# Another order of the stages in a software-pipelined loop over graphs, with stages that may belong to one turn later

**Profile.** One profiled execution on the slowest core, in us unless ns is written; L12 is line 12 of the kernel. 1 busy time (PEld: TensorE's weight loads), 2 busy tenths in 40 slices (PEclk: granted clock), 3 DMA queues, 4 the chain that ended last, 5 costly groups with the idle time before them and its releaser, 6 DMA issues. The chain is left out here.

```text
span 1375.6 us, 34967 instructions
## 1 busy us (share of the span) xinstructions
PE 1173.3 (85%) x10705; PEld 899.9 (65%) x10705; DVE 947.4 (69%) x3723; ACT 559.2 (41%) x1899; POOL 354.6 (26%) x379
## 2 busy tenths in 40 slices
PE   5589999999999999999999989657888888888886
PEld 2368778778778778778778777535555555555554
DVE  1476797797797797797797786336666666666665
ACT  0244454355355454454444444323333333333333
POOL 1143433334333343343343343100000000000000
PEclk9999999999999999999999999979999999999999
DMA  8100011001001001001001000000000000000000
GB/s 266 63 31 1 6 35 39 8 30 38 8 30 38 13 25 38 20 18 38 28 11 38 23 1 24 24 20 18 20 19 19 19 17 17 19 19 19 19 17 14
DMA packets 52502, 39.62 MB, mean 29 GB/s; under 512 B 5096, under 2 KB 49260, under 8 KB 52461
## 3 DMA queue, kind: packets, MB, share of 16 engines
q1 hardware_dynamic: 46564, 30.95, 7.5%
q10 hardware_dynamic: 5896, 8.15, 1.9%
HBM read 30.70 MB, written 8.39 MB: 28 GB/s over the span
## 5 line engine op out<-in xcount | busy, mean ns | idle before, releaser
L1696 PEld LDWEIGHTS bank<-h_parts,v_rec 128*128 128x128 bf16 x3840 | 130.0, 96 | 187.8 <-DVE h_parts L1569 178.0
L1696 PE MATMUL bank<-h_parts,v_rec 128*128 128x32 f16 x3840 | 164.7, 178 | 90.2 <-DVE h_parts L1569 89.9
L1678 PE MATMUL bank<-v_rec 128*128 128x384 bf16 x759 | 165.5, 327 | 0.0
L1279 PEld LDWEIGHTS bank<-statesT,w_in 128*128 128x128 f32 x1152 | 132.4, 192 | 15.9 <-DVE skip L763 13.8
L1279 PE MATMUL bank<-statesT,w_in 128*128 128x128 f32 x1152 | 140.4, 278 | 1.2 <-DVE skip L763 1.2
L1641 POOL TENSOR_TENSOR rstd<-var,root 128x1 f32<-128x1 f32 x64 | 34.6, 541 | 412.9 <-DVE var L1536 412.9
L1614 ACT ACTIVATE factor<-bank 128x32 f32<-128x32 f32 x256 | 51.2, 200 | 210.2 <-PE bank L1696 210.2
L1563 DVE TENSOR_TENSOR_SCAN cell<-factor,addend 128x64 f32<-128x64 f32 x256 | 74.6, 291 | 86.1 <-ACT addend L1616 72.3
L1113 POOL TENSOR_TENSOR shares<-expo,ssum 128x512 f32<-128x512 f32 x64 | 71.8, 1132 | 150.7 <-DVE ssum L662 150.7
L1569 DVE TENSOR_TENSOR h_parts<-o_gate,tanh_c 128x32 f16<-128x32 f32 x256 | 49.2, 192 | 76.0 <-ACT tanh_c L1620 76.0
L1670 PE MATMUL bank<-rowsT,u_rec 128*128 128x128 f32 x384 | 91.2, 321 | 0.4 <-ACT rowsT L1608 0.4
(11 more groups left out here) (227 smaller groups left out, 2635.5 us busy)
## 6 DMA issues: line engine op xcount, KB each, us to landing
adj_a<-in_adj SPq DMA_DIRECT2D x16, 512.0 KB, 3.7
adj_t<-in_adj SPq DMA_DIRECT2D x16, 512.0 KB, 4.5
x_scratch<-X SPq DMA_DIRECT2D x32, 128.0 KB, 1.9
x_in<-x_scratch SPq DMA_DIRECT2D x64, 64.0 KB, 1.8
out<-x_out SPq DMA_DIRECT2D x64, 64.0 KB
w_in<-in_in_wT ACTq DMA_DIRECT2D x1, 2336.0 KB, 14.1
w_out<-in_hy_out_wT ACTq DMA_DIRECT2D x1, 1024.0 KB, 11.6
consts<-in_consts SPq DMA_DIRECT2D x1, 352.0 KB
```

The costliest lines, as they stand in the source:

```text
L1279: last = T.matmul(psum[:, (j % KT) * 128:(j % KT + 1) * 128], w["in"][:, k, j * 128:(j + 1) * 128], statesT[:, k, :], start=(k == 0), stop ...
L1678: T.matmul(bank[6][:, C:4 * C], w["v"][:, 0, 0:F], w["v"][:, n, :], start=True, stop=True)
L1696: last = T.matmul(gates[q % 2][g][:, k * B:(k + 1) * B], w["v"][:, share, g * F:(g + 1) * F], h_parts[:, part, :], start=False, stop=True, ...
```

**Timings so far.**

- median of 3 runs: 1377.93 us (1376.58 to 1378.8)
- the profiled execution's own time: 1377.48 us
- its span: 1375.6 us
- TensorE (PE) busy: 1173.3 us, 85%
- VectorE (DVE) busy: 947.4 us, 69%
- ScalarE (ACT) busy: 559.2 us, 41%
- GpSimd (POOL) busy: 354.6 us, 26%
- chain that ended last: DVE 12%, PE 10%, ACT 8%, issue 4% of the span
- gated, first to third of three turns: 311.7 us to 414.5 us, so about 51.4 us a turn

**Reference program.**

```python
x = x + gnn(layernorm(x), adj)     # relu(x@W_upd + (adj^T @ (x@W_msg)) / degree + bias)
x = x + ffn(layernorm(x))          # below
x = x + att(layernorm(x), adj)     # elu(x@W_1 + softmax(mask(leaky_relu(logits))) @ x @ W_2)
x = x + recurrence(layernorm(x))   # sigmoid/tanh gates, step by step over the 256 tokens

def ffn(x):
    fx = x @ W_fx.T + b_fx; xm = x @ W_x.T + b_x             # 8 heads x 64
    sw = softmax((xm @ W_slice.T + b_slice) / temp)          # slc: shares of 64 slices
    st = einsum('bhnc,bhng->bhgc', fx, sw) / (sw.sum(2) + 1e-5)[..., None]
    ot = hydra(st)     # hyd: project, conv, silu, scan both ways, gate, rms norm, project
    return einsum('bhgc,bhng->bhnc', ot, sw) @ out_w.T + out_b
```

**Patch.** The tables of four engines get another order, and a stage written with "+" runs for the pair of one turn earlier: it belongs to the turn after its phase's own. So the list now begins with the tail of the turn before. Five turns are unrolled ahead of the loop in place of four, and four behind it in place of three (SyncE keeps its own). The layer statistics of slc and att get an empty instruction behind their wait. No stage's computation changes.

```diff
--- before.py
+++ after.py
@@ -143,40 +143,40 @@
 }
 
 
-ORDER = {engine: [tuple(stage.split(".")) for stage in stages.split()] for engine, stages in {
+ORDER = {engine: [(*stage.rstrip("+").split("."), int(stage.endswith("+"))) for stage in stages.split()] for engine, stages in {
     "sync": """
         gnn.stats att.stats att.add""",
     "tensor": """
-        hyd.project_bc hyd.project_x slc.norm gnn.norm att.norm slc.logits0 att.bilinear att.values0
-        gnn.hidden0 slc.logits1 att.values1 gnn.hidden1 hyd.decay_bw slc.logits2 att.logits0 hyd.cb
-        hyd.transpose att.logits1 gnn.messages0 hyd.decay_fw slc.logits3 hyd.project_z slc.pooled0
-        gnn.messages1 att.weights0 att.weights1 hyd.y att.out hyd.out hyd.squares slc.pooled1 hyd.token_rows
-        slc.states hyd.add slc.statesT slc.sharesT""",
+        hyd.out+ hyd.squares+ slc.pooled1+ hyd.token_rows+ slc.states+ hyd.add+ slc.statesT+ slc.sharesT+
+        hyd.project_bc slc.norm att.norm hyd.project_x slc.logits0 gnn.norm att.bilinear slc.logits1 gnn.hidden0
+        att.values0 att.values1 att.logits0 att.logits1 slc.logits2 hyd.decay_bw gnn.hidden1 slc.logits3 hyd.cb
+        hyd.transpose gnn.messages0 hyd.decay_fw hyd.project_z att.weights0 att.weights1 slc.pooled0
+        gnn.messages1 hyd.y att.out""",
     "scalar": """
-        gnn.adjacency hyd.conv_bc hyd.exp_dt hyd.activate_bc slc.norm gnn.norm att.norm hyd.conv_x hyd.decay
-        att.bilinear att.values0 gnn.hidden0 hyd.activate_x att.values1 slc.logits0 att.logits0 gnn.hidden1
-        slc.logits1 hyd.cb hyd.transpose att.exp0 att.logits1 hyd.gate att.exp1 slc.logits2 slc.logits3
-        att.weights0 att.weights1 slc.pooled0 hyd.gated hyd.out att.elu slc.pooled1 hyd.token_rows
-        slc.statesT slc.sharesT""",
+        att.elu+ slc.pooled1+ hyd.token_rows+ slc.statesT+ slc.sharesT+ hyd.conv_bc hyd.exp_dt hyd.activate_bc
+        att.norm slc.norm gnn.adjacency hyd.conv_x gnn.norm att.bilinear hyd.decay slc.logits0 gnn.hidden0
+        att.values0 att.values1 hyd.activate_x att.logits0 gnn.hidden1 slc.logits1 hyd.cb hyd.transpose att.exp0
+        att.logits1 att.exp1 hyd.gate att.weights0 att.weights1 slc.logits2 hyd.gated slc.logits3 hyd.out
+        slc.pooled0""",
     "vector": """
-        slc.stats slc.moments gnn.stats att.stats gnn.moments slc.rows att.moments hyd.conv_bc gnn.rows
-        att.rows hyd.activate_bc hyd.dt slc.max0 hyd.conv_x slc.minus_max0 hyd.activate_x att.mask slc.max1
-        slc.minus_max1 slc.sum0 att.leaky0 slc.inverse0 att.masked0 att.minus_max0 slc.max2 hyd.scan_bw
-        hyd.skip slc.minus_max2 slc.sum1 att.leaky1 slc.inverse1 att.masked1 att.minus_max1 gnn.degree0
-        hyd.scan_fw slc.max3 hyd.mix_fw gnn.scale0 gnn.mixed0 hyd.gate slc.minus_max3 hyd.mix slc.sum2
-        slc.inverse2 slc.sum3 slc.inverse3 hyd.gated att.inverse gnn.degree1 att.out att.negative gnn.scale1
-        gnn.mixed1 hyd.squares gnn.add att.elu slc.norms att.add slc.states hyd.add""",
+        att.inverse+ slc.sum3+ slc.inverse3+ gnn.degree1+ att.out+ att.negative+ gnn.scale1+ hyd.squares+
+        gnn.mixed1+ gnn.add+ att.elu+ att.add+ slc.norms+ slc.states+ slc.stats slc.moments gnn.stats hyd.add+
+        gnn.moments att.stats att.moments slc.rows att.rows gnn.rows att.mask hyd.conv_bc hyd.activate_bc hyd.dt
+        slc.max0 slc.minus_max0 hyd.conv_x slc.max1 slc.minus_max1 hyd.activate_x slc.sum0 att.leaky0
+        slc.inverse0 slc.max2 att.masked0 att.minus_max0 hyd.scan_bw hyd.skip slc.minus_max2 slc.sum1
+        gnn.degree0 att.leaky1 slc.inverse1 att.masked1 att.minus_max1 hyd.scan_fw hyd.mix_fw gnn.scale0
+        slc.max3 gnn.mixed0 hyd.gate hyd.mix slc.minus_max3 slc.sum2 hyd.gated slc.inverse2""",
     "gpsimd": """
-        hyd.bias slc.stats gnn.stats att.stats hyd.starts_bw hyd.decay_bw hyd.starts_fw hyd.decay_fw
-        slc.logits1 hyd.diag slc.logits2 hyd.mix slc.logits3 slc.pooled0 hyd.square_sums hyd.squares""",
+        hyd.starts_fw+ hyd.decay_fw+ slc.logits1+ hyd.diag+ slc.logits2+ hyd.mix+ slc.logits3+ hyd.square_sums+
+        slc.pooled0+ hyd.squares+ hyd.bias slc.stats att.stats gnn.stats hyd.starts_bw hyd.decay_bw""",
 }.items()}
 LAG = {"gnn": 0, "slc": 1, "hyd": 2, "att": 3}
 
 
 def run(engine, stages, k):
 
-    for phase, stage in ORDER[engine]:
-        i = k - LAG[phase]
+    for phase, stage, late in ORDER[engine]:
+        i = k - LAG[phase] - late
         if isinstance(k, int) and not 0 <= i < NP:
             continue
         stages[phase, stage](i)
@@ -184,12 +184,12 @@
 
 def turns(eng, engine, stages):
 
-    full = max(LAG.values()) + 1
-    for k in range(full):
+    last = max(LAG[phase] + late for phase, _, late in ORDER[engine])
+    for k in range(last + 1):
         run(engine, stages, k)
-    with eng.Fori(full, NP) as k:
+    with eng.Fori(last + 1, NP) as k:
         run(engine, stages, k)
-    for k in range(NP, NP + max(LAG.values())):
+    for k in range(NP, NP + last):
         run(engine, stages, k)
 
 
@@ -623,6 +623,7 @@
 
                 def slc_stats(i):
                     dve.wait_ge(*gnn.at("x", i))
+                    dve.nop(nofuse=True)
                     layer_stats("slc", i)
 
                 def slc_norm(i):
```

**Effect.** The edit saved 3.3% of the run time.

| | before | after |
|---|---|---|
| median | 1377.66 us (1376.58 to 1378.8, 4 runs) | 1332.07 us (1329.19 to 1332.3, 4 runs) |
| profiled execution's span | 1375.6 us | 1327.4 us |
| TensorE busy | 1173.3 us, 85% | 1148.1 us, 86% |
| VectorE busy | 947.4 us, 69% | 942.1 us, 71% |
| the recurrence's first load starts at | 908.1 us | 860.6 us |

The ratio is 0.9669, with a 95% interval of 0.9655 to 0.9683: 45.6 us less, and nearly all of it ahead of the recurrence (from its first load to the end 467.5 us before, 466.8 us after). The profiled execution of the changed kernel took 1329.19 us, the fastest of its four, so the traces show a little more gain than the medians: 47.5 us ahead of the recurrence (908.1 - 860.6).

The account below looks back on a forecast made before the run. TensorE and VectorE were taken to bound a full turn alternately: 2.4 + 1.6 = 4.0 us less 0.6 of new waits, 3.4 x 13 = 44, plus 2 for partial turns, so 1377.9 - 46 = 1332 us, between 1316 and 1354.

Parts of the forecast that it names:

- the wait of 2.40 us before messages1: TensorE's wait for mixed0 in a full turn, 13 times, 31.1 us in all; claimed to go, 2.40 us a turn.
- a lowered clock: TensorE's slow products and transposes behind that wait; some 1.6 us more a turn put down to the clock, granted at 0.97.
- the statistics would move into VectorE's idle time: slc.stats, slc.moments and gnn.stats, 2.3 us, go into VectorE's 2.11 us of idle time before hyd.add.
- y comes about 4 us earlier: In one turn, messages1 and mixed0 ready within 0.2 us of each other, and y about 4 us earlier than before.
- New small waits of 0.6 us: Waits expected in a turn: logits3 for minus_max1, project_z for scan_bw, weights1 for exp1; 0.6 us together, taken off the gain.
- 3.4 us a turn: Net gain claimed for each of 13 turns: 4.0 us at most less 0.6 of new waits, 44 us in all.
- busy time stays and idle time goes: Claim for the new order in a turn: nothing is added, busy time stays the same and only idle time goes.
- count of 48.5 us busy: TensorE's busy time in a turn of 51.4 us before the change; some 47 us at full clock.
- The way to the other side: Late slc.rows or adjacency leave TensorE dry before cb and at project_z, two 2.5 us gaps: about 1400 us; slower 0.05.
- The partial turns, 2 us: The incomplete turns at both ends of the loop, claimed to give perhaps 2 us.
- the total of 46 us: Whole kernel's forecast gain: 44 us from 13 turns and 2 us from the partial turns, 1377.9 to 1332 us.

**Why the prediction was right in its number, and where its steps were off.**

Main cause: a turn of the loop is one ring that goes through VectorE from hyd.add (the sum that ends the Hydra block of one pair) to mixed0 (which TensorE's second message products, messages1, wait for) and mix, and from there through TensorE from messages1 and y, the product that reads mix, round to hyd.add. The new orders make that ring 3.29 us shorter, 51.22 to 47.93 us; in the profiled executions the 13 full turns give 41.7 of the 47.5 us gained ahead of the recurrence. Of the 3.29 us, 0.9 lie on VectorE's piece (31.1 to 30.2 us) and 2.4 on the piece from mixed0 on (20.1 to 17.7 us), where TensorE's wait of 2.40 us is gone and its clock stays up. And it is the match of the tables that does it, not one of them: with all tables new but TensorE's the kernel took 1379.9 us, with TensorE's alone new 1466.99 us, against 1377.66 before and 1332.07 after. With the other tables new, TensorE's order brings the gain in three steps: the transposes of the layer norms ahead of project_x 1368.11 us, the att and slc logits early as well 1347.45 us, the attention weights' transposes ahead of messages1 as well 1332.07 us.

- *That the wait of 2.40 us before messages1 goes, and a lowered clock with it.* Right, but for one turn. After, messages1 takes 1.05 us in place of 2.09, TensorE's granted clock is 1.00 in place of 0.97, and the wait for mixed0 does not recur in the full turns. The prediction charged the lost clock in all 13 of them; the first, with the same gap of 2.39 us, had not lost it and took 49.4 us. The clock's part was measured by itself: with nine unneeded products in the gap of the old kernel no chain got shorter, and the turn fell by 1.46 us, where 1.6 had been put down. The Trainium skill, page "TensorE: Matmul & The Clock Gate", section "What's actually happening", names two states of the clock, 1.2 and 2.4 GHz; messages1 at 2.09 and 1.05 us, a factor of two for the same products, agrees.
- *That the statistics would move into VectorE's idle time and bring the chain to mixed0 forward by their length.* Half right. They moved: hyd.add waits 0.17 us where it waited 2.11. But the chain from hyd.add to mixed0 is only 0.9 us shorter, not 2.3. VectorE now meets four waits on it that it did not have, one for GpSimd and three for ScalarE, 1.54 us together; 2.3 less 1.54 would be 0.76. The sum had no term for waits of VectorE. How much of the 2.3 us arrives also depends on TensorE: with the statistics early and TensorE's old order this piece was 32.1 us, longer than before, with the norms ahead of project_x 30.9 us, and with the logits early as well 30.2 us. The Trainium skill, page "PSUM — Partial Sum Buffer", section "Engine vs sequencer instructions", calls VectorE's queue strictly first in, first out; the trace agrees: in the turn shown VectorE's instructions start in the order of its table, also behind each of the four waits.
- *That y comes about 4 us earlier.* Off in size: from hyd.add to y it was 35.3 us (362.18 - 326.84) and is 32.1 us (345.20 - 313.08), 3.2 us less. Of this 1.7 us are y starting at once when mix is done (0.14 us after it, in place of 1.82), and 1.5 us the earlier end of mix: 0.9 from the earlier mixed0, and 0.6 from a stage, minus_max3, that now stands behind mix.
- *New small waits of 0.6 us, by name logits3 for minus_max1, project_z for scan_bw, weights1 for exp1.* Mis-sized, and two of the three did not come. TensorE waits 0.84 us for exp1 and 0.26 us for rows_att, 1.1 us. That the sum came out at 3.4 us a turn beside a measured 3.29 is partly luck, then: with the measured clock and waits it would be 2.4 + 1.46 - 1.1 = 2.8 us. The rest is busy time that TensorE saved beyond what was counted, 48.4 us in a turn before and 46.3 after for the same instructions, 2.1 us in place of 1.6.
- *That busy time stays and idle time goes.* Wrong as a sentence, and the prediction's own count of 48.5 us busy, some 47 at full clock, says otherwise: in a turn TensorE is busy about 2.1 us less and idle about 1.2 us less. The clock is inside the busy time.
- *The way to the other side: mask and max1 ahead of silu_x make it late, TensorE runs dry before cb and at project_z, each time losing clock, about 1400 us.* It did not come to pass: TensorE waits for VectorE in neither place. But a relation of it, ahead of project_x, is real and close. With nothing but the three statistics stages put back behind hyd.add the kernel took 1387.1 us: TensorE waits 2.70 us for the rows, project_x takes 5.32 us in place of 3.74, and 2.3 us of moved work costs 4.44 us a turn. In the order of before, project_x itself covered that time, 3.8 us of TensorE work that needs no rows. The change gave this cover up, and the statistics in the idle time are what pays for it.
- *The partial turns, 2 us.* Too low. In the profiled executions 5.8 of the 47.5 us lie outside the 13 full turns, 1.7 ahead of the first and 4.1 behind the last, while the full turns gave 41.7 us where 44 were put down; so the total of 46 us is helped by two errors that go opposite ways. Cutting the turns at another point, with the old cyclic order, brought some 4 us by itself (1372.54 us): the first full turn began 2.8 us sooner, and two late turns kept the full clock. What makes the first of these was not found.

What filling the gap with useful work brings was measured too: with both attention weights' transposes behind messages1 again the kernel took 1347.45 us, 1.36 us a turn more, though the clock stayed at 1.00. So the 2.4 us behind mixed0 are of two kinds: the clock alone takes that piece of the old order from 20.1 to 18.7 us, and 1.0 us more comes of the order at full clock. The place of the transposes is worth more than that 1.0 us because the other new orders without it make the piece 19.1 us. The move of minus_max3 alone, and ScalarE's and GpSimd's tables alone, were not tried.

**What to carry to other kernels.**

In a pipelined loop over several engines, find the ring that sets the turn, and cut its time at two or three events: a gap on one engine (TensorE's 2.40 us) and idle time on another (VectorE's 2.11 us) can belong to the same ring. Change the tables of all engines together and test them together: a stage moved forward on one engine gains nothing while its reader stands behind something else, and loses much if the reader was moved and it was not. And count a wait of TensorE with the slow work behind it: here 2.40 us of idling cost 1.46 us on top in most turns, though not in all.

**What the runs showed of the hardware that was not expected.**

Gaps of one length had different prices, even within one kernel. In the kernel before, messages1 took 2.09 us after a wait of 2.40 us; but in the first full turn it took 1.13 us after a wait of 2.39 us, y began 1.93 us behind its start in place of 3.55, and the turn was 49.4 us long:

```profile
155.26 1.13 PE L1226 MATMUL bank<-hid,adj_f 128*128 128x129 f32 x8 [2.39 <-DVE mixed L613]
156.22 1.04 PE L1411 MATMUL bank<-consts,e_t 128*128 128x128 f32 x8
157.19 0.69 PE L1335 MATMUL bank<-mix,xtok 64*64 64x64 f32 x32
```

After a wait of 2.26 us, in the kernel with all tables new but TensorE's, it took 1.16 us in every turn, and the granted clock of the whole stretch stayed at 1.00:

```profile
312.60 1.16 PE L1228 MATMUL bank<-hid,adj_f 128*128 128x129 f32 x8 [2.26 <-DVE mixed L613]
```

That kernel was no faster than before in spite of it, 1379.9 us. With the norms early the gap was 2.26 us too, and some turns ran at a granted clock of 1.00 in 49.97 us, others at 0.97 in up to 51.15 us. In the kernel with only the turn's beginning moved, all turns had a gap of about 2.4 us, and most took 51.1 us at 0.97, but two took 49.8 us at 1.00; there messages1 took 1.16 us also in turns of 51.1 us, in which the slow work came later. So the length of the gap before messages1 does not settle by itself whether the clock is lost, nor which work behind it runs slow. What does was not tried.
